# First attention layer: three bank pairs for the score tiles, softmax sums inverted between two transposes, a head's first maxima pair issued a head sooner

## The edit

The turned score tiles get three bank pairs (2-3, 4-5, 6-7) in place of two. The values have bank 6 alone, and ScalarE copies their result to SBUF (`o_raw`), where it is scaled and split. The sums go to bank 7 (head 6: bank 0). Their inverse is taken in three operations: a transpose of blocks of 32 x 32, a reciprocal of one column of each block (16 columns), and a transpose of these columns, spread over 32, back into the bank. The first pair of score tiles for the maxima of head h + 2 is computed at the end of head h's steps, ahead of its values; the steps of head h + 1 then do pairs 1 to 7. Waits are changed to fit.

```diff
-ST_BANK = 2
+SUM_BANK = 7
+ST_BANK, ST_SLOTS = 2, 3
 def sum_bank(h):
-    return O_BANK if h == HEADS - 1 else 0
+    return 0 if h == HEADS - 2 else SUM_BANK
+
+def st_bank(t):
+    return ST_BANK + 2 * (t % ST_SLOTS)
...
-    r_bc = sb("r_bc", [P, BANK])
+    o_raw = sb("o_raw", [P, BANK])
...
+    sum_t = sb("sum_t", [P, BANK // 32, 32])
+    inv_t = sb("inv_t", [P, BANK // 32])
...
-            nc.scalar.activation(o_stage[:, 0, :], ps[:, O_BANK + h % 2, :], ACT.Copy).then_inc(o_hi_done, 1)
+            nc.scalar.activation(o_stage[:, 0, :], o_raw[:], ACT.Copy).then_inc(o_hi_done, 1)
+
+        def output_copy(b, h):
+            if h >= 1:
+                act.wait_ge(o_done, b * HEADS + h)
+            act.wait_ge(pv_ready, b * HEADS + h + 1)
+            nc.scalar.activation(o_raw[:], ps[:, O_BANK, :], ACT.Copy).then_inc(o_copied, 1)
...
                 if h >= 1:
                     output_hi(b, h - 1)
+                output_copy(b, h)
...
         def output(b, h, between=None):
             dve.wait_ge(sum_ready, b * HEADS + h + 1)
-            nc.vector.reciprocal(r_bc[:], ps[:, sum_bank(h), :]).then_inc(inv_done, 1)
+            r = ps[:, sum_bank(h), :]
+            nc.vector.transpose(sum_t[:].rearrange("p g c -> p (g c)"), r).then_inc(sum_turned, 1)
+            dve.wait_ge(sum_turned, b * HEADS + h + 1)
+            nc.vector.reciprocal(inv_t[:], sum_t[:, :, 0]).then_inc(inv_done, 1)
             dve.wait_ge(inv_done, b * HEADS + h + 1)
-            o = ps[:, O_BANK + h % 2, :]
-            nc.vector.tensor_tensor(o, o, r_bc[:], ALU.mult).then_inc(o_scaled, 1)
+            nc.vector.transpose(r, inv_t[:].unsqueeze(2).broadcast_to([P, BANK // 32, 32])).then_inc(inv_turned, 1)
+            dve.wait_ge(o_copied, b * HEADS + h + 1)
+            dve.wait_ge(inv_turned, b * HEADS + h + 1)
+            nc.vector.tensor_tensor(o_raw[:], o_raw[:], r, ALU.mult).then_inc(o_scaled, 1)
...
-                    for t in range(QT):
+                    for t in range(0 if h == 0 else 1, QT):
                         row_max(b, h + 1, t)
                     shifts(b, h + 1)
+                    if h < HEADS - 2:
+                        row_max(b, h + 2, 0)
...
-        def step(b, h, t, more):
+        def step(b, h, t):
+            at = t if h == 0 else t + 1
+            more = h < HEADS - 1 and at < QT
             if more:
-                scores(b, h + 1, t, 0)
+                scores(b, h + 1, at, 0)
...
-            if h == 0 and t < 2:
+            if t >= ST_SLOTS:
+                pe.wait_ge(exp_done, b * HEADS * KT + h * KT + t - ST_SLOTS + 1)
+            elif h == 0 and t < 2:
                 pe.wait_ge(qk_lo_done, b * QK_ITEMS + (14, 16)[t])
-            else:
-                pe.wait_ge(exp_done, b * HEADS * KT + h * KT + t - 1)
+            elif h >= 1 and t == 2:
+                pe.wait_ge(o_copied, b * HEADS + h)
+                if h >= 2:
+                    pe.wait_ge(o_scaled, b * HEADS + h - 1)
...
         def sums_across(b, h):
             pe.wait_ge(acc_done, b * HEADS * ADDS + (h + 1) * ADDS)
+            if h < HEADS - 2:
+                pe.wait_ge(exp_done, b * HEADS * KT + (h + 1) * KT + 6)
...
         def values(b, h):
-            e = h % 2
-            if h >= 2:
-                pe.wait_ge(o_done, b * HEADS + h - 1)
             for k in range(KT):
-                pe.wait_ge(exp_done, b * HEADS * KT + h * KT + k + 1)
+                pe.wait_ge(exp_done, b * HEADS * KT + h * KT + max(k + 1, 6))
...
-                    step(b, h, t, h < HEADS - 1)
+                    step(b, h, t)
...
                 if 1 <= h < HEADS - 1:
-                    pe.wait_ge(max_done, b * HEADS * 2 * QT + (h + 2) * 2 * QT - 1)
                     sums_across(b, h - 1)
+                if h < HEADS - 2:
+                    for c in range(2):
+                        scores(b, h + 2, 0, c)
                 values(b, h)
```

More of the change, by code:

```diff
@@ L140, in layer0 @@
     sum_ready = sem("sum_ready")
+    sum_turned = sem("sum_turned")
     inv_done = sem("inv_done")
+    inv_turned = sem("inv_turned")
     pv_ready = sem("pv_ready")
+    o_copied = sem("o_copied")
     o_scaled = sem("o_scaled")
@@ L321, in exp @@
             act.wait_ge(st_ready, b * HEADS * KT + h * KT + t + 1)
-            bank = ST_BANK + 2 * (t % 2)
+            bank = st_bank(t)
             nc.scalar.activation(pt[:, t, :], ps[:, bank:bank + 2, :].rearrange("p a n -> p (a n)"), ACT.Exp
@@ L499, in output @@
             dve.wait_ge(o_hi_done, b * HEADS + h + 1)
-            nc.vector.tensor_tensor(o_stage[:, 1, :], o, o_stage[:, 0, :].bitcast(F32), ALU.subtract).then_inc(o_done, 1)
+            nc.vector.tensor_tensor(o_stage[:, 1, :], o_raw[:], o_stage[:, 0, :].bitcast(F32), ALU.subtract).then_inc(o_done, 1)
         def qk_lo(b, i):
@@ L618, in scores @@
                 pe.wait_ge(qk_loaded[s], b * ((HEADS + 2 - s) // SLOTS * 64) + (h // SLOTS + 1) * 64)
-                if h >= 3:
-                    pe.wait_ge(inv_done, b * HEADS + h - 2)
             if not (h == 0 and step == 0):
@@ L632, in scores_turned @@
                              (k_lo[rows, e, cols], q_hi[rows, s, :]), (one_row[rows, :], q_sh[rows, e, :]))[n]
-            return nc.tensor.matmul(ps[:, ST_BANK + 2 * (t % 2) + c, :], keys, queries, start=(n == 0), stop=(n == 3))
-        def step(b, h, t, more):
+            return nc.tensor.matmul(ps[:, st_bank(t) + c, :], keys, queries, start=(n == 0), stop=(n == 3))
+        def step(b, h, t):
+            at = t if h == 0 else t + 1
+            more = h < HEADS - 1 and at < QT
             if more:
-                scores(b, h + 1, t, 0)
+                scores(b, h + 1, at, 0)
             if t == 0:
@@ L650, in step @@
             if more:
-                scores(b, h + 1, t, 1)
+                scores(b, h + 1, at, 1)
                 scores_turned(b, h, t, 0, 2)
@@ L667, in values @@
         def values(b, h):
-            e = h % 2
-            if h >= 2:
-                pe.wait_ge(o_done, b * HEADS + h - 1)
             for k in range(KT):
-                pe.wait_ge(exp_done, b * HEADS * KT + h * KT + k + 1)
+                pe.wait_ge(exp_done, b * HEADS * KT + h * KT + max(k + 1, 6))
                 for c in range(2):
-                    last = nc.tensor.matmul(ps[c * HD:(c + 1) * HD, O_BANK + e, :], v_sb[:, k, h * HD:(h + 1) * HD],
+                    last = nc.tensor.matmul(ps[c * HD:(c + 1) * HD, O_BANK, :], v_sb[:, k, h * HD:(h + 1) * HD],
                                             pt[:, k, c * BANK:(c + 1) * BANK], start=(k == 0), stop=(k == KT - 1))
@@ L719, in tensor @@
                 for t in range(KT):
-                    step(b, h, t, h < HEADS - 1)
+                    step(b, h, t)
                     if h == HEADS - 1 and t == KT // 2:
-                        pe.wait_ge(inv_done, b * HEADS + h - 1)
                         sums_across(b, h - 1)
                 if 1 <= h < HEADS - 1:
-                    pe.wait_ge(max_done, b * HEADS * 2 * QT + (h + 2) * 2 * QT - 1)
                     sums_across(b, h - 1)
+                if h < HEADS - 2:
+                    for c in range(2):
+                        scores(b, h + 2, 0, c)
                 values(b, h)
-            pe.wait_ge(inv_done, b * HEADS + HEADS - 1)
+            pe.wait_ge(o_scaled, b * HEADS + HEADS - 1)
             pe.wait_ge(o_moved, b * HEADS * 32 + 2 * 32)
             project(b, 0, range(0, 6))
-            pe.wait_ge(o_done, b * HEADS + HEADS - 1)
             sums_across(b, HEADS - 1)
```

## What the kernel has to compute

```python
# first layer: B = 8, C = 512, N = 1024, 8 heads of 64 channels
h = group_norm(x, gn_scale, gn_bias).reshape(B, C, N)
q, k, v = split(einsum('oc,bcn->bon', qkv_w, h) + qkv_b)
attn = softmax(einsum('bhcn,bhcm->bhnm', q / 8, k), axis=-1)
out = einsum('bhnm,bhcm->bhcn', attn, v)
x = x + einsum('oc,bcn->bon', proj_w, out) + proj_b
# second layer: attention over 2 x 512 x 64 x 64, not touched
```

## Baseline

| | before |
|---|---|
| median of three executions | 2667.38 us |
| profiled execution: time / span | 2666.0 us / 2664.2 us |
| granted TensorE clock, mean | 0.998 |
| busy share of the span: PE / PEld / DVE / ACT / POOL | 98 / 68 / 67 / 35 / 40% |
| chain that ended last: PE / issue / DMA | 88 / 5 / 3% |
| row maxima on VectorE, L481, 1024 times | 657.1 us, 687 ns each |
| reciprocal on VectorE, L493, 64 times | 214.9 us, 3357 ns each |
| exponential on ScalarE, L323, 512 times | 523.6 us, 1027 ns each |
| load of a head's keys, issue to landing, median | 4.8 us |

### Profiler output for the unedited kernel

The page is one execution under the profiler, slowest core; times in us unless marked ns, Lnnn a source line. Parts: engine busy times, 40 slices in busy tenths (PEclk is TensorE's granted clock), DMA queues, the critical chain, the costliest instruction groups (busy, mean ns, idle before and its releaser), DMA issues.

```text
span 2664.2 us, 39014 instructions
## 1 busy us (share of the span) xinstructions
PE 2604.4 (98%) x13824; PEld 1819.8 (68%) x13824; DVE 1785.3 (67%) x2531; ACT 941.6 (35%) x1158; POOL 1071.5 (40%) x453
## 2 busy tenths in 40 slices
PE   6999999999999999999999999999989999999998
PEld 5665765765586567557665765765578888888887
DVE  5688479658847874885688479658665565556555
ACT  2343144235314432451343144234332343234322
POOL 0496079329806940991496079229800000000000
PEclk9999999999999999999999999999999999999999
DMA  3662554265345525443662554264343222322232
GB/s 131 186 151 76 170 138 112 88 200 137 87 146 164 127 93 182 118 96 113 185 151 78 172 139 107 87 205 100 88 143 107 67 78 67 106 75 79 72 93 79
DMA packets 149210, 319.19 MB, mean 120 GB/s; under 512 B 22992, under 2 KB 23632, under 8 KB 149072
## 3 DMA queue, kind: packets, MB, share of 16 engines
q1 hardware_dynamic: 146512, 317.09, 41.8%
q10 hardware_dynamic: 2560, 0.26, 0.1%
HBM read 176.50 MB, written 100.66 MB: 104 GB/s over the span
## 4 chain that ended last, share of the span: by engine, by line
PE 88%; issue 5%; DMA 3%; ACT 1%; DVE 1%; POOL 1%; SPq 1%; POOLq 0%; DVEq 0%
PE ps L633 15%; PE ps L674 15%; PE ps L605 13%; PE ps L1123 13%; PE ps L695 7%; PE ps L624 7%; PE ps L683 6%; PE ps L1074 4%; PE ps L1083 2%; PE ps L663 2%; PE ps L1095 2%; PE ps L1065 2%; DMA l_k_ll<-l_k_ll 1%; ACT pt L323 1%; POOL acc L294 1%
## 5 line engine op out<-in xcount | busy, mean ns | idle before, releaser
L294 POOL TENSOR_TENSOR acc<-acc,pt 128x1024 f32<-128x1024 f32 x384 | 913.3, 2378 | 30.1
L481 DVE TENSOR_REDUCE half_max<-ps 128x1 f32<-128x512 f32 x1024 | 657.1, 687 | 148.9 <-PE ps L624 148.5
L323 ACT ACTIVATE pt<-ps 128x1024 f32<-128x1024 f32 x512 | 523.6, 1027 | 360.8 <-PE ps L633 359.6
L294 POOL TENSOR_TENSOR acc<-pt 128x1024 f32<-128x1024 f32 x64 | 153.5, 2398 | 808.3 <-ACT pt L323 808.3
L624 PE MATMUL ps<-k_hi_rows,q_hi_rows 64*128 64x512 f32 x1024 | 445.2, 466 | 7.2 <-DVE half_max L481 6.5
L674 PE MATMUL ps<-pt,v_sb 128*64 128x512 f32 x2048 | 451.1, 593 | 0.0
L674 PEld LDWEIGHTS ps<-pt,v_sb 128*64 128x64 f32 x2048 | 145.7, 137 | 289.0 <-issue 267.9
L605 PE MATMUL ps<-ho,wqkv_hi 128*128 128x512 f32 x1024 | 323.2, 397 | 0.0
L633 PE MATMUL ps<-q_hi_rows,k_hi_rows 64*128 64x512 f32 x1024 | 311.5, 438 | 5.1 <-ACT pt L323 5.1
L624 PEld LDWEIGHTS ps<-k_hi_rows,q_hi_rows 64*128 64x128 f32 x1024 | 175.8, 183 | 169.3 <-DVE half_max L481 62.9
L633 PE MATMUL ps<-q_lo_rows,k_hi_rows 64*128 64x512 f32 x1024 | 268.0, 392 | 0.0
(11 more groups left out here) (108 smaller groups left out, 3727.6 us busy)
## 6 DMA issues: line engine op xcount, KB each, us to landing
k_hi_rows<-k_hi_scratch SPq DMA_DIRECT2D x128, 256.0 KB, 4.8
k_lo_rows<-k_lo_scratch SPq DMA_DIRECT2D x128, 256.0 KB, 4.4
ho<-o_stage SPq DMA_DIRECT2D x128, 256.0 KB, 3.7
x_sb<-x_scratch SPq DMA_DIRECT2D x36, 512.0 KB, 5.0
x_res<-x_scratch SPq DMA_DIRECT2D x66, 256.0 KB, 3.0
xb<-x SPq DMA_DIRECT2D x32, 512.0 KB, 5.7
q_hi_scratch<-pt SPq DMA_DIRECT2D x64, 256.0 KB, 2.6
q_lo_scratch<-pt SPq DMA_DIRECT2D x64, 256.0 KB, 3.2
```

The source lines that it names most:

```text
L294: nc.gpsimd.tensor_tensor(sums, pt[:, 0, :] if j == 1 else sums, pt[:, j, :], ALU.add).then_inc(acc_done, 1)
L323: nc.scalar.activation(pt[:, t, :], ps[:, bank:bank + 2, :].rearrange("p a n -> p (a n)"), ACT.Exp).then_inc(exp_done, 1)
L481: nc.vector.tensor_reduce(half_max[:, c * QT // 2 + t, half:half + 1], ps[:, c, :], AX_X, ALU.max, negate=True).then_inc(max_done, 1)
```

## Forecast, written ahead of the run

VectorE's maxima were taken to set the pace of the heads' steps. Heads 0 to 6 gain 0.6 us a batch and the last head about 1.1: 1.7 us, over eight batches 14 us, giving 2653 us, range 2637 to 2675.

## Timing with the edit

Run time went up by 0.63%.

The changed kernel took 2683.14 us (median of four executions, 2682.04 to 2684.28) against 2667.43 us before: ratio 1.0063, 95% interval 1.0048 to 1.0078. It is slower, by 15.7 us; the forecast was 14 us faster.

The account below looks back on a forecast made before the run.

Parts of the forecast that it names:

- VectorE sets the pace, a step without maxima takes 0.93 us, the steps shrink to 10.1: First layer's attention heads: VectorE's maxima hold seven steps at 1.28 us, the last falls to 0.93; 10.44 becomes 10.1 us.
- The moved pair costs about 0.25 us on TensorE, so heads 1 to 5 gain 0.1 each: Maxima pair moved before the values: costs about 0.25 us on TensorE against 0.35 saved in the steps, heads 1 to 5.
- Head 0 loses 0.25 us, head 6 gains 0.35: Head 0 does a ninth pair and loses 0.25 us; head 6 has no pair to do in advance and gains 0.35.
- The last head gains 1.1 us, the limit that GpSimd's additions set: Last head, third bank pair: steps fall from 9.2 to about 7.6 us, but sums await GpSimd's additions; about 1.1 counts.
- The way to the other side: keys that land too late for the early pair: Early pair needs keys a values phase sooner; 1 us waits at six heads, eight batches cost 48 us; slower: chance 0.16.
- The reciprocal lies under the values and isn't waited for: During the values: the 3.36 us reciprocal goes, but VectorE isn't waited for there; transposes, a copy and maxima pair replace it.

## Review

### Why the prediction was wrong

The cause of the slowdown is the maxima pair issued a head sooner, the early pair. With that pair alone taken back, the kernel took 2660.94 us (ratio to before 0.9986, interval 0.9976 to 0.9995) against 2683.14 us with it (1.0063, 1.0048 to 1.0078). The pair, two matmuls that each use half of the array's rows, costs in two ways: TensorE's time in every batch, and in some batches waits for keys. Batches with such waits are called disturbed, the others quiet.

**VectorE sets the pace, a step without maxima takes 0.93 us, the steps shrink to 10.1.** Right: VectorE's maxima stayed at 0.64 us, in six of the seven steps that have maxima a weight load still waited for one of them, and the steps took 10.08 us where they took 10.44.

**The moved pair costs about 0.25 us on TensorE, so heads 1 to 5 gain 0.1 each.** This is the step of the sum that failed first. Inside the steps matmuls alternate between the row halves, and four add 0.47 us to the chain, so a pair is 0.23. Between the sums and the values, which use all 128 rows, the pair's own weight load, 0.18 us, lies open ahead of it: the pair takes 0.43. The values behind it take 7.02 us on the chain where they took 6.87, which fits their own first weight load, 0.13 us, lying open as well. That is 0.58 against a saving of 0.36, and a head, from the start of one head's values to that of the next, grew from about 18.33 to 18.54 us. The trace of the kernel before had both prices. Its last head's values come straight behind half-row matmuls and take 7.02 us, and the first half-row matmul behind a head's values adds 0.42 by itself. And the scores of head 0 that stand between full-row matmuls, those that compute queries and keys, take 0.43 in its chain of waits:

```profile
559.80 0.43 PE ps L624 x2
560.23 2.26 PE ps L605 x9
```

The Trainium skill, "TensorE: Matmul & The Clock Gate", Part 3 on packing small matmuls, says that matmuls in different row groups run together, and that a weight load overlaps matmuls in flight only when its row group differs. This trace agrees on the first: two matmuls of 0.49 to 0.50 us each end within 0.50 together. On the second it agrees where half-row and full-row matmuls meet, where the pair's weight load starts 0.53 us after the last sums' matmuls started. It differs among the values: their weight loads of 0.14 us use the same rows as the matmuls in flight, start with them, and stay hidden, two matmuls every 0.43 us. So what lies open is the weight load at a change between half-row and full-row matmuls; why there and not among full-row ones, no run shows.

**Head 0 loses 0.25 us, head 6 gains 0.35.** Head 6 gained 0.31. Head 0 lost 0.81: it does nine pairs, and the ninth waits for VectorE, which has 16 maxima back to back before it (its second weight load waits 0.35 us for a maximum), besides the open weight loads. With the early pair alone taken back, the stretch up to head 0's values was 82.17 us again, as before, where it had been 82.97.

**The last head gains 1.1 us, the limit that GpSimd's additions set.** The limit was right, the assumption that the additions stay as they are was not. The head's steps and values did shorten by 1.50 us, but the last sums came 0.94 us later after the values, so 0.56 stayed. The scaled output moved from PSUM to SBUF, so the subtraction has two inputs in SBUF, and the addition that meets it takes 2.78 us, not 2.37. With the scaled output written to PSUM instead, the additions' mean went from 2430 back to 2377 ns; with that and no early pair, the last head gained 1.08 us a batch.

**The way to the other side: keys that land too late for the early pair.** It was named, at 2701 us, with all ways to a slower kernel at 0.16, and it was real but came in part of the batches. In the profiled execution three batches took 245.96, 242.27 and 244.21 us beside 240.6 for a quiet one, together some 10 us. With the early pair's keys issued ahead of the low-order parts of keys and queries, which are needed later, the batches were at 240.6 to 240.7 from the third on, and the time was 2676.19 us (1.0040, 1.0025 to 1.0054). What the forecast missed is that the wait feeds itself: a late pair delays VectorE's work on the output, the subtraction then falls onto GpSimd's addition and takes 1.2 to 2.9 us in place of 0.69, the next head's keys are issued only after it, and they are later still. With the subtraction reading PSUM the time was 2670.86 us (1.0022, 1.0012 to 1.0031), though the early pair stayed. Between the heads the long subtraction does harm only together with the early pair: with the pair alone taken back, the median subtraction took 1.85 us, and heads 2 to 6 took 18.31 to 18.35 us, as in the kernel before.

**The reciprocal lies under the values and isn't waited for.** Right as far as the runs go: 3.36 us of reciprocal became 1.7 us of transposes and a short reciprocal, and with the early pair gone and the scaled output in PSUM heads 1 to 6 took 18.30 to 18.39 us, as in the kernel before. No run takes the new inversion back alone.

So a quiet batch lost 1.12 us where the forecast had 1.7 gained. Of the 2.8 between them, heads 1 to 5 are 0.31 each (0.1 forecast as gain, 0.21 lost), 1.55; head 0 is 0.56, the last head 0.54, what follows it 0.13 and head 6 0.04. Between the two profiled executions, 16.7 us apart, the three disturbed batches lost 13.1 us, some 10 of them in waits for keys, three quiet ones 3.2, the first batch 0.7, and all else gained 0.3. Which transfers make a batch disturbed and another quiet was not tried.

### What to carry to other kernels

Price a matmul that is moved by its neighbours at the new place: here its weight load was hidden between matmuls on the other half of the rows, and lay open between matmuls that use them all, and the matmuls behind it lost 0.15 us as well. Moving work ahead of a buffer's arrival needs the issue moved as well; where the next load waits on the work that this load releases, one late transfer goes on from head to head. And moving an operand from PSUM to SBUF can slow another engine: look for what runs beside it.

### What the runs showed of the hardware

A subtraction on VectorE with both inputs in SBUF and an addition on GpSimd that reads SBUF hold each other up, whichever begins second: an addition begun 0.13 us into the subtraction took 2.78 us in place of 2.37, and a subtraction begun inside an addition took up to 2.87 us in place of 0.69. The scaling beside it, with one input in PSUM, kept to 0.69 us throughout. The Trainium skill, "SBUF — State Buffer", Who interferes with whom, says so: VectorE's second SBUF input goes through the port pair that GpSimd uses, and one blocks the other for a whole instruction. The traces nearly agree: of the 0.56 us that the subtraction still had to run, the addition lost 0.41. With one input taken from PSUM both delays were gone (693 ns at most, additions 2377 ns on average).
